# Eight HBM-to-HBM copies moved in one DMA queue of a two-layer masked convolution

**Trace summary.** One profiled execution on the slowest core, in us unless ns is written; L12 is line 12 of the kernel. 1 busy time (PEld: TensorE's weight loads), 2 busy tenths in 40 slices (PEclk: granted clock), 3 DMA queues, 4 the chain that ended last, 5 costly groups with the idle time before them and its releaser, 6 DMA issues.

```text
span 464.2 us, 6061 instructions; the slowest of 8 cores (452.9 to 464.2 us)
## 1 busy us (share of the span) xinstructions
PE 411.8 (89%) x2332; PEld 260.6 (56%) x2332; DVE 234.6 (51%) x449; ACT 181.7 (39%) x246; POOL 62.1 (13%) x178
## 2 busy tenths in 40 slices
PE   4999799999779979949998550899999999999997
PEld 2786458776546535624555220356677556675665
DVE  2187695869978889997784354411011112011110
ACT  2343735354235597993966343110011101011123
POOL 2120400101000432111122021010000100000001
PEclk9968899999979998988999585799999999999999
DMA  6999999999160001115969663067988951322222
GB/s 195 300 324 312 327 327 329 315 329 331 68 161 9 1 1 47 45 52 116 225 175 223 175 126 124 0 227 243 261 164 174 253 192 80 143 119 97 114 114 91
DMA packets 15804, 80.15 MB, mean 173 GB/s; under 512 B 1952, under 2 KB 4384, under 8 KB 15008
## 3 DMA queue, kind: packets, MB, share of 16 engines
q1 hardware_dynamic: 15776, 79.77, 59.2%
HBM read 61.94 MB, written 34.59 MB: 208 GB/s over the span
## 4 chain that ended last, share of the span: by engine, by line
PE 60%; DMA 20%; DVE 13%; issue 2%; POOL 2%; ACT 2%; SPq 1%; POOLq 0%; ACTq 0%; DVEq 0%
PE psum L977 56%; DMA big<-xs 7%; DMA store<-xl 7%; DMA big<-xu 5%; DVE bn L730 5%; PE psum L1105 2%; PE psum L1039 2%; DVE store L902 2%; DVE big L897 1%; POOL big L556 1%; ACT store L601 1%; DVE sc L739 1%; DVE big L886 1%; DVE big L866 1%; DVE store L891 0%
## 5 line engine op out<-in xcount | busy, mean ns | idle before, releaser
L977 PE MATMUL psum<-store,wparts 128*128 128x384 f16 (+36 forms) x1530 | 221.7, 304 | 3.1 <-DVE big L886 3.1
L977 PEld LDWEIGHTS psum<-store,wparts 128*128 128x128 f16 x1530 | 138.7, 97 | 82.4 <-issue 5.5
L977 PE MATMUL psum<-store,bands 128*128 128x384 f32 (+23 forms) x384 | 120.6, 463 | 8.3 <-DMA bands<-wb 4.7
L977 PEld LDWEIGHTS psum<-store,bands 128*128 128x128 f32 x384 | 72.8, 203 | 43.2 <-issue 21.1
L950 DVE TENSOR_SCALAR big<-psum,sc 128x512 f32<-128x512 f32 (+10 forms) x16 | 15.0, 940 | 82.6 <-PE psum L977 81.4
L683 ACT ACTIVATE big<-psum,sc 128x512 f32<-128x512 f32 (+12 forms) x21 | 17.1, 816 | 88.7 <-PE psum L977 87.5
L730 DVE BATCH_NORM_STATS2 bn<-big 128x6 f32<-128x512 f32 x64 | 39.3, 679 | 22.6 <-DMA big<-xu 22.4
L730 DVE BATCH_NORM_STATS2 bn<-store 128x6 f32<-128x512 f32 (+4 forms) x88 | 44.1, 565 | 11.8 <-POOL store L536 11.7
L592 ACT ACTIVATE store<-psum 128x128 f32<-128x128 f32 (+10 forms) x22 | 17.7, 807 | 64.0 <-PE psum L977 62.0
L601 ACT ACTIVATE store<-store,sc 128x128 f32<-128x128 f32 (+15 forms) x32 | 37.2, 1195 | 12.6 <-DMA store<-xl 8.9
L977 PE MATMUL psum<-big,wparts 128*128 128x504 f16 (+5 forms) x168 | 36.8, 364 | 6.0 <-DVE store L886 6.0
(11 more groups left out here) (181 smaller groups left out, 279.3 us busy)
## 6 DMA issues: line engine op xcount, KB each, us to landing
big<-xu SPq DMA_DIRECT2D x16, 1023.5 KB, 22.1
out_u<-xu SPq DMA_DIRECT2D x16, 1023.5 KB, 14.5
store<-xl SPq DMA_DIRECT2D x2, 1032.0 KB, 19.5
out_l<-edges SPq DMA_DIRECT2D x2, 1024.0 KB, 7.3
store<-xl SPq DMA_DIRECT2D x2, 968.0 KB, 19.7
out_l<-big SPq DMA_DIRECT2D x2, 960.0 KB, 4.7
store<-xl SPq DMA_DIRECT2D x2, 904.0 KB, 24.5
store<-xl SPq DMA_DIRECT2D x2, 840.0 KB, 24.3
```

Source lines behind the costliest of these rows:

```text
L977: ins = T.matmul(out[:, t:t + cnt, o:o + width], wt, src[:, :, p0:p0 + width], start=b not in seen, stop=last_of[b] == n)
```

**Starting point.**

- time, median of 3 runs: 465.35 us (465.3 to 466.9)
- profiled execution, its own time: 465.94 us
- its span, slowest core (core 2): 464.2 us
- spans of the 8 cores: 452.9 to 464.2 us
- TensorE busy: 411.8 us (89%)
- VectorE, ScalarE, GpSimd busy: 234.6, 181.7, 62.1 us
- moved by DMA: 80.15 MB

**Task.**

```python
def _conv(x, weight):                       # both layers
    causal_mask = jnp.tril(jnp.ones((H, W), dtype=bool))
    xm = jnp.where(causal_mask, x, 0)
    y = conv(xm, weight[:, None], padding=((5, 0), (5, 5)), feature_group_count=16)
    return jnp.where(causal_mask, y, 0)

def _gn(v, G=8, eps=1e-5):                  # mean and variance over 2 channels x 2048 x 2048
    return (v - m) / sqrt(s + eps)

x = x + _conv(_gn(x), L0_conv_weight)       # x: (1, 16, 2048, 2048) float32
x = x + _conv(_gn(x), L1_conv_weight)
```

**Modification.** The program of SyncE issues eight copies of the upper half directly after the tenth residual load, before it waits for the first place in the ring to come free. Before, one copy was issued behind each of the last eight residual loads. The other eight copies stay where they were, behind the output's stores. The number of transfers and their bytes are the same.

```diff
--- before.py
+++ after.py
@@ -500,10 +500,10 @@
 
             n_upper = 0
             for k in range(NE):
+                if n_upper == 0 and XS_AFTER[k] >= 0:
+                    for n_upper in range(1, UPPER_B + 1):
+                        store_upper(n_upper - 1)
                 load_xs(k)
-                if k >= NE - UPPER_B:
-                    store_upper(n_upper)
-                    n_upper += 1
 
             for s, (ch, q) in enumerate(STEPS1):
                 sp.wait_ge(s_fixed, s + 1)
```

**After the run.** New time over old: 0.9597, so faster.

| | before | after |
|---|---|---|
| time, median of 4 runs each | 465.33 us (465.03 to 466.90) | 446.86 us (446.37 to 447.43) |
| ratio | | 0.9597, 95% interval 0.9573 to 0.9622 |
| profiled execution's span | 464.2 us | 444.6 us (slowest core now core 4) |
| spans of the 8 cores | 452.9 to 464.2 us | 441.3 to 444.6 us |
| second layer's sums ready, by core | 275.3 to 286.7 us | 264.5 to 267.7 us |

What follows compares the result with a forecast made beforehand. Late residual loads, held up by copies on the wire, were taken to bound the stretch before the second layer's sums. Sums 20 us earlier, less some 3 us, left 16 to 17: 465.35 - 16.5 = 448.9, predicted 449 us, range 443 to 457.

Steps and rivals of the forecast that it cites:

- The cause: From about 215 us to the second layer's sums, late-arriving loads set the end; VectorE waits 26.6 us for residual loads.
- the wire alone: From 230 to 250 us copies fill the DMA engines at 68 to 102%, moving 206 to 211 GB/s.
- The sum: Followed step by step, the second layer's sums come near 267 us, 20 us earlier.
- the last mixing of a residual: The last 896-column mix before the second layer's sums comes at 262 us instead of 282.
- The last loads: Waits of the last eight residual loads shrink to bare transfer, 3 to 4 us for 384 to 448 KB.
- the next limit: ScalarE, 17.7 us busy between 250 and 290 us, can't be squeezed much further.
- TensorE's early work on the second layer: TensorE's work ahead for the second layer, 8.0 and 4.4 us, ends at about 265 us.
- The deduction of 3 us: Some 3 us off the 20 for ScalarE's queue and cores whose copies hurt less, leaving 16 to 17 us.
- The free gap: From about 138 us the eight copies, 8.38 MB at about 208 GB/s, take some 40 us, ending near 178.
- No new wait: The first load behind the block is just being issued near 178 us; VectorE wants its data only at 194.9.
- The rival: The block delays loads or code fetches from 177 us on, for about 469 us; slower given 0.03.

**Why the prediction was right, and where a step was off.**

The prediction was 449 us in a range of 443 to 457; the kernel took 446.86 us, 18.5 us less than before, ratio 0.9597.

**The cause.** The prediction said that copies on the wire hold up the residual loads from 215 us on, and that VectorE's waits for them delay the second layer's sums. That is the main cause, and it was shown: with the eight copies left out altogether the kernel ran at 0.9597 (0.9567 to 0.9627) of the kernel before, the same ratio as with the eight copies issued early in one block. After the change VectorE's wait for these loads, 26.6 us on the slowest core before, was at most 1.1 us at a time and 1.6 us in all on any core, and the sums came at 267.73 us instead of 286.75.

**The load on the wire is enough for it; the place in the queue is not needed.** The prediction spoke of the wire alone, while before the change the loads also stood behind copies in one queue. With the copies issued late by ScalarE, into a queue of their own, the kernel took 1.0031 of the time before, and one 704 KB load needed 22.4 us with no copy ahead of it in its queue. In that run three copies left together, so it doesn't tell how much the order adds where a load does stand behind a copy. With each late copy cut into packets of about 4 KB the kernel was slower by 1.3% in SyncE's queue and by 1.2% in ScalarE's: from 215 to 280 us, on the eight cores, the DMA engines moved 168 to 189 and 154 to 168 GB/s while busy for a larger share of the time (87 to 91 and 84 to 95%) than with whole copies (181 to 199 GB/s at 74 to 85%).

**The sum.** The sums were expected near 267 us and came at 264.5 to 267.7; the last mixing of a residual was expected at 262 and began at 262.47. The last loads, of 384 and 448 KB, were to take 3 to 4 us and took 3.5 and 4.1. ScalarE was named as the next limit: it is busy 10.00 of the 10 us from 250 to 260. TensorE's early work on the second layer was to end at about 265, and ended before 264.

**The deduction of 3 us** was the term of the sum that was mis-sized. The prediction took it off the 20 us for ScalarE's queue and for cores that the copies hurt less, and came to 16.5; 18.5 was measured. Between the slowest cores of the two profiles the sums came 19.0 us earlier, where 20 were expected, so of what was taken off at most 1 us came about there. Before, the cores' sums were ready from 275.3 to 286.7 us, after, from 264.5 to 267.7. Core 1 gained 10.2 us and core 2 21.6, but the metric is the slowest core, and it was the cores with the largest waits that set it; those that gained little had time to spare.

**The free gap** was the step that went wrong in its size, and the conclusion drawn from it held partly by luck. The block of eight copies was to take 40 us at 208 GB/s and end near 178 us, before the next load wants the wire, with 17 us to spare. It ended at about 193 us on the slowest core. The rate was the mistake: 208 GB/s had been read where loads run among the copies; at 165 GB/s the 8.38 MB take 51 us (an estimate). From 142 to 182 us, where the block was nearly alone, the eight cores moved 158 to 176 GB/s at a DMA share of 97 to 107%; from 235 to 260 us, where only loads run after the change, 98 to 119 GB/s took 30 to 35%. The load issued at 177.79 us therefore took 15.8 us; it landed at 193.6 and was used at 195.61. "No new wait" held on six cores, by 0.1 to 4.6 us, and failed on two, where VectorE waited 0.47 and 1.05 us for this load. None of this can be seen in the time.

**The rival**, that the block delays what comes from 177 us on and the kernel ends at about 469 us, did begin to act, on that one load: on the two cores just named it cost VectorE a wait. The rest of it did not come about.

**Which of the copies cost the time.** With four left behind the last four loads the loss against the change was 9.7 us, with four left behind the four loads before these 3.9 us, at nearly equal waits of VectorE (10.1 and 9.5 us on the slowest core of each). The sums of these two cores came 9.9 and 4.1 us later than after the change. In the first run three of the four waits lie behind TensorE's last first-layer step, in the second all but the end of the last one lie ahead of it. That TensorE's pace covers a part of the earlier waits is read from these times; it was not tried by itself.

**What to carry to other kernels.**

Look in the slices for a stretch in which the DMA engines are idle, and put transfers there that nothing waits for; the price of the same bytes was 18.5 us in one place and nothing measurable in the other. Reckon when the block will be through by a rate measured for such transfers alone and with all cores at it, not where other loads run among them, and compare with the time at which the next load's data are used, on the core where that comes soonest. Here the reckoned 17 us of room were between 4.6 us and a wait of 1.05 us. Another issuing queue was no remedy while the wire was full.

**What the runs showed of the hardware that was not expected.**

- Copies from HBM to HBM took more of the DMA engines' time for their bytes than loads into SBUF: 158 to 176 GB/s (bytes counted once, 142 to 182 us, eight cores) at a DMA share of 97 to 107%, against 98 to 119 GB/s at 30 to 35% for loads alone. Where both ran together, from 220 to 250 us before the change, it was 180 to 229 GB/s at 74 to 90%. Why was not tried.
- A 1 MB copy moved as 16 packets of 64 KB. Cut by columns into two transfers of 128 rows of 4 KB, the copies lowered what the full wire moved (150 GB/s at a share of 105% in one stretch, where it had been 206 at 102%) and made the kernel 1.3% slower.
- A load in a queue without copies got little of the wire while three copies ran from another queue: 704 KB in 22.4 us, where loads of the same size took 4.0 and 5.2 us after the change. In 10 us of that stretch the loads' queue moved 12 to 31% of the bytes, by core, and 40 to 58% with the copies' packets at 4 KB.
- Before the change the cores differed by 11.4 us in when their sums were ready (even ones 283.2 to 286.7, odd ones 275.3 to 280.8 in the profiled execution), though their work is alike; with the copies moved the difference is 3.2 us. The unevenness came in with the late copies. It is not a matter of the core's number: in 20 further executions of the kernel before, in each pair of neighbours (0 and 1, 2 and 3, and so on) now the even and now the odd core took longer, mostly by 5 to 9 us. Why one of a pair falls behind wasn't tried.
